# Softmax sums as a column of the attention product in a vision-transformer layer

## What was changed

Every head's values get a seventeenth column that holds ones. It is written once into the staging tile `v_near` by GpSimd and travels with the values through HBM, so rows in HBM are 272 instead of 256 values long. The attention product of a group then gives 17 columns for each head, the last of which is the sum of the exponentials. VectorE's `sums` step (sum and reciprocal ahead of the product) goes, and `shares` takes the reciprocal of that column out of PSUM before it multiplies. The rest's attention still uses sums of its own. To make room, `tok_bias`, `rest_share` and `zeros_bf` move into other tiles. All entries of `PLAN` are given anew; five engines' orders and the banks change. The diff, cut to its core:

```diff
--- before.py
+++ after.py
@@ -11,6 +11,7 @@
 P = 128
 DIM, HEADS = 256, 16
 HEAD_DIM = DIM // HEADS
+WITH_ONE = HEAD_DIM + 1
 FC = DIM // P
 PC = PIXELS // P
 LN_EPS = 1e-5
@@ -56,7 +57,7 @@
     every = {kind: tiles for kind in ("embed", "h1", "stats1", "moments1", "rstd1", "norm1", "t1", "y1", "v", "v_out",
                                       "residual", "o", "stats2", "moments2", "rstd2", "norm2", "t2", "y2", "r", "fv",
                                       "out")}
-    every |= {kind: groups for kind in ("score", "scores", "exp", "sums", "shares", "transpose", "probs", "attend",
+    every |= {kind: groups for kind in ("score", "scores", "exp", "shares", "transpose", "probs", "attend",
                                         "turn", "attention", "v_in")}
     every |= {kind: linear for kind in ("q", "k")}
     every |= {kind: mixes for kind in ("scale", "sum", "fk", "square")}
@@ -73,101 +74,100 @@
...
     "gpsimd": {
-                "tok_split": [0],
-                "rstd1": [1, 2, 3, 5, 7, 11, 13, 16, 17],
+                "rstd1": [0, 2, 5, 6, 7, 8, 10, 12, 14],
+                "tok_split": [1],
...
     "vector": {
-                "h1": [0, 2, 6, 14, 17, 24, 35, 43, 46],
-                "norm1": [9, 12, 13, 22, 25, 29, 40, 51, 53],
-                "pixels": [11, 15, 20, 23, 26],
-                "scores": [31, 33, 39, 42, 57, 59, 76, 80],
-                "sums": [32, 41, 44, 54, 62, 64, 82, 85],
-                "shares": [37, 52, 60, 63, 77, 79, 88, 96],
+                "h1": [0, 5, 7, 10, 12, 17, 20, 29, 31],
+                "norm1": [3, 13, 22, 23, 28, 32, 36, 42, 43],
+                "pixels": [4, 9, 14, 18, 24],
+                "scores": [41, 45, 46, 48, 50, 52, 58, 61],
+                "shares": [51, 53, 54, 59, 66, 70, 74, 82],
...
     "tensor": {
-                "embed": [0, 1, 2, 3, 5, 9, 31, 34, 38],
-                "t1": [4, 6, 7, 14, 15, 20, 37, 45, 52],
-                "v": [8, 12, 13, 21, 22, 26, 42, 59, 60],
-                "score": [25, 28, 33, 35, 49, 53, 70, 75],
-                "attend": [32, 44, 54, 57, 72, 74, 83, 89],
-                "turn": [36, 48, 58, 61, 76, 78, 86, 94],
-                "o": [47, 62, 67, 68, 81, 84, 90, 98, 113],
-                "fk": [88, 92, 97, 103, 108, 111, 116, 118, 126, 127],
-                "r": [93, 104, 112, 115, 119, 121, 123, 128, 129],
-                "fv": [102, 106, 114, 117, 122, 124, 125, 130, 131],
+                "embed": [0, 1, 2, 3, 5, 7, 9, 10, 15],
+                "t1": [4, 8, 14, 17, 19, 23, 26, 33, 37],
+                "v": [6, 11, 16, 21, 22, 27, 32, 48, 51],
+                "score": [28, 34, 39, 45, 50, 56, 64, 68],
+                "attend": [53, 59, 60, 65, 72, 77, 79, 86],
+                "turn": [57, 63, 66, 71, 74, 80, 90, 92],
+                "o": [61, 67, 70, 78, 82, 84, 98, 99, 111],
+                "fk": [91, 97, 103, 104, 110, 113, 119, 121, 126, 128],
+                "r": [93, 94, 107, 109, 116, 117, 123, 124, 129],
+                "fv": [106, 108, 115, 118, 122, 125, 127, 130, 131],
...
     "banks": {
-                "embed": [2, 3, 2, 3, 2, 2, 5, 5, 2],
-                "t1": [2, 3, 4, 5, 2, 3, 3, 4, 3],
+                "embed": [2, 3, 4, 5, 6, 3, 6, 7, 2],
+                "t1": [7, 2, 5, 6, 3, 3, 4, 5, 6],
...
@@ -224,19 +223,21 @@
         rest_qT = sb("rest_qT", [P, FC, BATCH, REST])
         kT = sb("kT", [P, FC, BATCH, SEQ])
         km = sb("km", [P, KM_RING, FC, 2 * GB, QUAD, HEADQ])
-        v_near = sb("v_near", [P, V_RING, DIM])
-        vb = sb("vb", [P, BATCH, QUAD, SETS, HEAD_DIM])
+        v_near = sb("v_near", [P, V_RING, HEADS, WITH_ONE])
+        vb = sb("vb", [P, BATCH, QUAD, SETS, WITH_ONE])
         diff = sb("diff", [P, 2, HEADS, HEADQ])
         probs = sb("probs", [P, 3, HEADS, HEADQ])
         row_max = sb("row_max", [P, 2, HEADS])
-        row_sum = sb("row_sum", [P, 2, HEADS])
         row_inv = sb("row_inv", [P, 2, HEADS])
         pT = sb("pT", [P, 2, SETS, P])
         attn_tok = sb("attn_tok", [P, 2, DIM])
         rest_q = sb("rest_q", [P, FC, BATCH, REST, OCT])
         rest_own = rest_q[:].rearrange("p c b i h -> p (c b i h)").rearrange("p (c g n) -> p c g n", c=FC, g=MAIN)
         rest_diff = sb("rest_diff", [P, HEADS, SEQ])
-        rest_tok = rest_diff[:].rearrange("p s k -> p (s k)")[:, 0:2 * DIM].rearrange("p (n c d) -> p n c d", n=2, c=FC)
+        rest_room = rest_diff[:].rearrange("p s k -> p (s k)")[:, 0:2 * DIM]
+        rest_tok = rest_room.rearrange("p (n c d) -> p n c d", n=2, c=FC)
+        rest_share = rest_room.rearrange("p (g c r) -> p g c r", g=MAIN, c=FC)
+        tok_bias = rest_room[:, 0:DIM]
         rest_p = sb("rest_p", [P, OCT, FC, HALF])
         rest_max = sb("rest_max", [P, HEADS])
         rest_total = sb("rest_total", [P, HEADS])
...
@@ -454,15 +454,18 @@
                 if kind == "v":
                     t, = a
                     act.wait_ge(v_done, t + 1)
+                    if t == 0:
+                        act.wait_ge(ones_ready, 1)
                     if t >= V_RING:
                         act.wait_ge(v_stored[t - V_RING], 16)
-                    nc.scalar.activation(v_near[:, t % V_RING], home("v", t)[:, 0:DIM], ACT.Copy).then_inc(v_ready, 1)
+                    nc.scalar.activation(v_near[:, t % V_RING, :, 0:HEAD_DIM],
+                                         home("v", t)[:, 0:DIM].rearrange("p (h d) -> p h d", d=HEAD_DIM),
+                                         ACT.Copy).then_inc(v_ready, 1)
                 if kind == "exp":
                     g, = a
                     act.wait_ge(diff_ready, g + 1)
                     if g >= 3:
                         act.wait_ge(transposed, g - 2)
-                        act.wait_ge(inv_ready, g - 2)
                     nc.scalar.activation(probs[:, g % 3], diff[:, g % 2], ACT.Exp,
                                          scale=HEAD_DIM ** -0.5).then_inc(exp_ready, 1)
                 if kind == "probs":
...
@@ -548,6 +551,7 @@
         @block.gpsimd
         def _(pool):
             nc.gpsimd.memset(power[:], -0.5).then_inc(zeroed, 1)
+            nc.gpsimd.memset(v_near[:].rearrange("p r h e -> p (r h) e")[:, :, HEAD_DIM:], 1.0).then_inc(ones_ready, 1)
             nc.gpsimd.memset(vb[:, 0:BATCH // 2].rearrange("p b m j d -> p (b m j d)"), 0.0).then_inc(vb_zeroed, 1)
             nc.gpsimd.memset(rest_p[:].rearrange("p g c k -> p (g c) k")[:, :, SEQ:], 0.0).then_inc(zeroed, 1)
 
...
@@ -636,6 +640,7 @@
                 if kind == "constants":
                     dve.wait_ge(dma_const, 16)
                     dve.wait_ge(dma_cols, 16)
+                    dve.wait_ge(embedded, 1)
                     nc.vector.tensor_copy(ident_bf[:], ident).then_inc(bf_ready, 1)
                     nc.vector.tensor_copy(causal_bf[:], causal.unsqueeze(1).to_broadcast([P, 8, HEADQ])
                                           ).then_inc(bf_ready, 1)
...
@@ -665,14 +670,6 @@
                     nc.vector.tensor_tensor(diff[:, g % 2], main_scores,
                                             row_max[:, g % 2].unsqueeze(2).to_broadcast([P, HEADS, HEADQ]),
                                             ALU.subtract).then_inc(diff_ready, 1)
-                if kind == "sums":
-                    g, = a
-                    dve.wait_ge(exp_ready, g + 1)
-                    nc.vector.tensor_reduce(row_sum[:, g % 2], probs[:, g % 3], AX.X, ALU.add).then_inc(sum_ready, 1)
-                    dve.wait_ge(sum_ready, g + 1)
-                    if g >= 2:
-                        dve.wait_ge(shared, g - 1)
-                    nc.vector.reciprocal(row_inv[:, g % 2], row_sum[:, g % 2]).then_inc(inv_ready, 1)
                 if kind == "rest_scores":
                     dve.wait_ge(rest_scored, 1)
                     nc.vector.tensor_reduce(rest_max[:], rest_scores, AX.X, ALU.max).then_inc(rest_max_ready, 1)
...
@@ -687,19 +684,21 @@
                     dve.wait_ge(rest_sum_ready, 1)
                     nc.vector.reciprocal(rest_inv[:], rest_total[:]).then_inc(rest_inv_ready, 1)
                     dve.wait_ge(rest_inv_ready, 1)
-                    nc.vector.tensor_tensor(rest_share[:].rearrange("p g c r -> p (g c) r"),
+                    nc.vector.tensor_tensor(rest_share.rearrange("p g c r -> p (g c) r"),
                                             token_of_row.unsqueeze(1).to_broadcast([P, HEADS, HEADQ]),
                                             rest_inv[:].unsqueeze(2).to_broadcast([P, HEADS, HEADQ]),
                                             ALU.mult).then_inc(rest_share_ready, 1)
                 if kind == "shares":
                     g, = a
                     dve.wait_ge(attended, g + 1)
-                    dve.wait_ge(inv_ready, g + 1)
+                    n = g % 2
                     if g >= 2:
                         dve.wait_ge(turned, g - 1)
-                    n = g % 2
```

(120 more changed lines are left out.)

## The program it belongs to

```python
h = einsum('bnp,dp->bnd', patches, W) + b                 # 32 x 36 tokens, 768 pixels to 256
x = layernorm(h)
q, k, v = x @ Wq.T + bq, x @ Wk.T + bk, x @ Wv.T + bv     # split into 16 heads
scores = where(causal, q @ k.T / sqrt(16), -inf)          # per image and head, 36 x 36
h = h + (softmax(scores) @ v) @ Wo.T + bo
x = layernorm(h)
xr, xk = mu_r * x + (1 - mu_r) * prev(x), mu_k * x + (1 - mu_k) * prev(x)
h = h + sigmoid(xr @ W_r.T) * (square(relu(xk @ W_k.T)) @ W_v.T)
```

## The kernel as it stood

| | |
|---|---|
| time, median of 3 runs | 117.25 us (116.5 to 117.95) |
| the profiled execution's own time | 117.89 us |
| its span in the profile | 116.1 us |
| TensorE busy (matmul) | 108.6 us, 94% |
| VectorE busy | 76.3 us, 66% |
| ScalarE busy | 64.5 us, 56% |
| GpSimd busy | 41.4 us, 36% |
| chain that ended last | 86% TensorE, 6% DMA, 4% DMA queue, 1% VectorE |
| granted TensorE clock | full in all of the 40 slices |

### Its profile

The page is one execution under the profiler, slowest core; times in us unless marked ns, Lnnn a source line. Parts: engine busy times, 40 slices in busy tenths (PEclk is TensorE's granted clock), DMA queues, the critical chain, the costliest instruction groups (busy, mean ns, idle before and its releaser), DMA issues.

```text
span 116.1 us, 3547 instructions
## 1 busy us (share of the span) xinstructions
PE 108.6 (94%) x1381; PEld 91.0 (78%) x1381; DVE 76.3 (66%) x167; ACT 64.5 (56%) x159; POOL 41.4 (36%) x64
## 2 busy tenths in 40 slices
PE   6995798999999999999999999899999999999990
PEld 4674687988887799988788886778897888888970
DVE  4800578997604779886867689599997963456332
ACT  4240026556594582549566585495974868578320
POOL 8963506499300005037028834002220151332500
PEclk9999999999999999999999999999999999999999
DMA  3899999512322222047713343310000011011212
GB/s 94 232 257 309 402 394 392 206 61 75 89 47 90 73 67 55 0 147 219 226 35 108 117 124 41 38 21 0 0 6 6 3 45 45 0 51 48 82 53 90
DMA packets 13673, 12.62 MB, mean 109 GB/s; under 512 B 5720, under 2 KB 11480, under 8 KB 13656
## 3 DMA queue, kind: packets, MB, share of 16 engines
q1 hardware_dynamic: 13656, 12.39, 35.1%
HBM read 10.02 MB, written 2.36 MB: 107 GB/s over the span
## 4 chain that ended last, share of the span: by engine, by line
PE 86%; DMA 6%; SPq 4%; issue 1%; DVE 1%; ACT 0%
PE psum L777 48%; PE psum L806 10%; DMA pix<-patches 6%; PE psum L800 5%; PE psum L859 4%; PE psum L813 4%; PE psum L838 3%; PE psum L849 3%; SPq L350 2%; PE psum L869 2%; PE psum L909 2%; PE psum L828 2%; PE psum L886 1%; SPq L347 1%; PE psum L924 1%
## 5 line engine op out<-in xcount | busy, mean ns | idle before, releaser
L556 POOL TENSOR_SCALAR var_eps<-moments 128x1 f32<-128x1 f32 x18 | 4.9, 270 | 46.2 <-DVE moments L601 46.1
L777 PE MATMUL psum<-w,y 128*128 128x256 f32 x72 | 18.2, 384 | 0.0
L777 PE MATMUL psum<-y,w 128*128 128x256 f32 (+1 forms) x80 | 17.4, 362 | 0.0
L777 PEld LDWEIGHTS psum<-y,w 128*128 128x128 f32 x80 | 13.6, 190 | 2.1 <-issue 0.4
L777 PEld LDWEIGHTS psum<-w,y 128*128 128x128 f32 x72 | 12.7, 190 | 1.8 <-ACT qT L430 0.4
L731 DVE SCALAR_TENSOR_TENSOR mixed<-y,one_less_mu,mixed 128x256 f32<-128x256 f32 (+1 forms) x20 | 9.0, 492 | 6.2 <-ACT mixed L521 6.2
L559 POOL TENSOR_TENSOR rstd<-var_eps,power 128x1 f32<-128x1 f32 x18 | 12.5, 694 | 1.5
L806 PE MATMUL psum<-tok_parts,pix_parts 128*128 128x256 f32 x90 | 12.1, 289 | 0.5 <-ACT y L421 0.5
L806 PEld LDWEIGHTS psum<-tok_parts,pix_parts 128*128 128x128 f32 x90 | 11.2, 191 | 1.0 <-ACT y L421 0.7
L661 DVE TENSOR_REDUCE row_max<-psum 128x16 f32<-128x512 f32 x8 | 5.5, 684 | 8.1 <-PE psum L838 7.9
L611 DVE TENSOR_SCALAR normed<-h,moments,rstd 128x256 f32<-128x256 f32 x18 | 8.1, 448 | 2.4 <-POOL rstd L559 2.3
(11 more groups left out here) (82 smaller groups left out, 212.4 us busy)
## 6 DMA issues: line engine op xcount, KB each, us to landing
pix<-patches SPq DMA_DIRECT2D x7, 384.0 KB, 7.4
v_rest<-v_far SPq DMA_DIRECT2D x18, 128.0 KB
v_far<-v_near SPq DMA_DIRECT2D x9, 128.0 KB, 1.7
out<-h SPq DMA_DIRECT2D x9, 128.0 KB, 1.7
vb<-v_far SPq DMA_DIRECT2D x32, 32.0 KB, 1.9
tok_w<-w_tok SPq DMA_DIRECT2D x3, 256.0 KB, 4.2
pix<-patches SPq DMA_DIRECT2D x6, 128.0 KB, 3.9
w<-w_k SPq DMA_DIRECT2D x1, 256.0 KB, 7.7
```

The source lines that it names most:

```text
L556: nc.gpsimd.tensor_scalar(var_eps[:, which, t:t + 1], moments[:, which, t, 1:2], LN_EPS, None, ALU.add).then_inc(eps_added[which], 1)
L777: last = nc.tensor.matmul(result, stationary(f), moving(f), start=f == 0, stop=f == FC - 1)
```

## Timing with the edit

The edit cost 3.5% of the run time.

The changed kernel takes 121.59 us (median; 120.97 to 125.1) beside 117.60 us for the kernel before on the same chip: a ratio of 1.035, 95% interval 1.023 to 1.048. The run of 125.1 us had the lowest mean clock (0.956) and is left out of the ratio. The profiled execution took 120.97 us, with a span of 119.2 us (before 116.1).

The account below looks back on a forecast made before the run. The prediction took TensorE to bound the kernel, busy for 108.6 of 116.1 us. Its terms, -0.5 (bank) + 0.33 (columns) + 0.3 (end) - 0.3 (half the other gap), gave about -0.2 us, so 117.1 us, between 116.1 and 118.3 us.

Parts of the forecast that it names:

- The sums on VectorE are worth nothing directly: VectorE, off the chain of waits: eight sums of 678 ns, 5.4 us in all, go and buy nothing directly, only slack.
- One column in sixteen costs TensorE 0.33 us: Attention product on TensorE: one more column in sixteen adds 5.2 us / 16 = 0.33 us.
- The start gains 0.5 us from a bank that is free: Before the first split embedding: the new order frees it from the bank that made it wait, 0.5 us gained.
- The end may cost 0.3 us: Last mix: two products, not three, stand between the second key product and the last one; 0.3 us lost, a guess.
- The failed step: TensorE's 0.6 us gap in a score product, counted as slack: half won, 0.3 us gained; no new wait in the sum.
- The rival that was named: Each group's turn waits for the reciprocal after the attention product: 2.35 us more, 119.6 us; chance of slower 0.07.

## Review

### Why the prediction was wrong

It forecast 117.1 us, no change; measured were 121.59 us.

- **The sums on VectorE are worth nothing directly: right.** VectorE's busy time fell from 76.3 to 72.3 us. With the column but the old order of work the kernel took 117.47 us beside 117.32 us, ratio 1.0015 (0.9973 to 1.0057).
- **One column in sixteen costs TensorE 0.33 us: right in kind.** With the old order the attention products rose from 5.2 to 5.4 us.
- **The start gains 0.5 us from a bank that is free: right in sign, the size partly luck.** The first split embedding began 0.97 us earlier, and its wait for the bank is gone. But 0.66 us of this is the third pixel tile, whose products began at 11.80 instead of 12.46 us; with 256 instructions added at the start the same order had them at 12.53 us.
- **The end may cost 0.3 us: no.** The last run of products took 8.68 us in both kernels.
- **The failed step: half of the 0.6 us gap in a score product may be won, and the new order opens no wait on TensorE.** That gap had been put down as slack. It has no wait of the program in it, and it lies where one block of 256 TensorE instructions ends and the next, loaded over a DMA queue, has yet to come. The new order puts such a place at the start of the rest's scores, 128 products with 128 weight loads, so that nearly a whole block is used up in 1.8 us, and the next block's load began 1.2 us into that time and took 1.9 us. The gap grew from 0.63 to 2.7 us (0.54 + 2.2), and behind it the granted clock fell from 2.4 to 1.2 GHz, for another 1.6 us.
- **The rival that was named (each group's turn waits for the reciprocal, as no other product stands there) did not come about either.** No wait of TensorE is put down to the reciprocal, and its premise was misread: in the new table at least one other piece stands between each group's attention product and its turn (for the fifth group, the rest's scores).

The main cause of the slower time is thus the new order of work, not the column: with the column and the old order nothing measurable was lost. In the profiled execution TensorE ran out of instructions behind the rest's scores, 2.2 us ahead of the first transposition of the second norm (0.63 us was the only such gap before), and the half clock after it took 1.64 us (another run kept the full clock and took 121.25 us, so this term is not the same in every run). Moving block ends by 128 instructions (64 tiny products at the idle start) took that stall away, and by 256 brought it back (1.9 us, 120.81 us).

Taking it away alone gained nothing (121.19 us). The new order also sends the last group's values behind the rest's loads, where they land 9.8 us after issue, against 2.8 us at most before, and TensorE, coming earlier, waited 2.5 us for them in that run's profile. With the block ends moved and these loads sent first the changed kernel took 118.69 us, a ratio of 1.013 (1.008 to 1.018) to the kernel before, beside 1.034 (1.027 to 1.040) with the block ends alone moved. With the loads alone sent first the ratio was 1.019 (1.008 to 1.030), with the stall still there (2.0 us in its profile); so how much of the time the stall costs by itself, once the values are early, stays open.

What is left with both undone is about 1.5 us by the ratio. In the profile, TensorE takes 95.95 instead of 94.48 us from the first split embedding to the last product: it is idle for 0.5 us more and busy for 1.0 us more (94.78 instead of 93.82 us). Some 0.2 us of the latter is the column; the rest was not traced.

### What to carry to other kernels

On an engine that is busy without a break, read every small "issue" gap before calling it slack: if it lies amid instructions that wait for nothing, number the engine's instructions and see whether the gaps stand at equal distances. Where hundreds of very short products follow each other, try spreading longer products among them (the kernel before does; it was not tried in the new order), and judge a new order by what stands in the same 256 instructions. When one limit is taken away and the time stays, look for a second one at the same place. When a change brings a new order with it, cost the two apart: here the change of arithmetic was neutral and the order cost 3.5%.

### What was not expected of the hardware

- In the profiles of the eight kernels TensorE stopped eleven times (0.2 to 2.2 us) between 70 and 78 us without a wait of the program that explains it. The first instruction behind each stop was number 1,729, 1,985 or 2,241, always 193 beyond a multiple of 256, and it came 1.2 to 1.8 us after the end of a load on the instruction queue.
- One 16 KB block took 0.94 us to load at 68.9 us, and another 1.88 us at 72.3 us in the same execution.
- A load of 34 KB issued behind the rest's last loads landed 9.8 us after its issue, while the 16 DMA engines together were busy to a share of about 0.3.
